# A mixture-of-experts kernel on eight cores: GpSimd issues the next expert's gate/up chunks earlier among the loads of a routed expert's down projection

## The edit

Of the four first gate/up chunks of the next expert, number 0 stays where it was. Numbers 1 and 2 are issued ahead of the down's third quarter (before: 1 between the third and the fourth, 2 after the fourth), and number 3 between the third and the fourth (before: after the fourth). No load, wait or buffer is added or taken away. It acts at positions 1 to 7.

```diff
             if nxt:
                 gather(e, nxt, 0)
                 gather(e, nxt, 1)
+            if pos < NE:
+                load_gu(e, pos + 1, 1)
+                load_gu(e, pos + 1, 2)
             load_down(e, pos, 2)
             if nxt:
                 gather(e, nxt, 2)
             if pos < NE:
-                load_gu(e, pos + 1, 1)
+                load_gu(e, pos + 1, 3)
             load_down(e, pos, 3)
             if nxt:
                 gather(e, nxt, 3)
-            if pos < NE:
-                load_gu(e, pos + 1, 2)
-                load_gu(e, pos + 1, 3)
```

## The program it belongs to

```python
# x: (1, 8192, 2048) f32
x = _layernorm(x + attention(x))          # 32 heads, window 1024, ALiBi
x = _layernorm(x + ffn(x))

def ffn(x):                               # 8 experts, top 2, D=2048, F=1408
    probs = softmax(x @ gate_w.T); w, ids = top_k(probs, 2); w /= w.sum()
    for each expert e:
        h = silu(x @ w_gate[e]) * (x @ w_up[e])
        routed += gates[:, e] * (h @ w_down[e])
    return routed + (silu(x @ sw_gate) * (x @ sw_up)) @ sw_down
```

## Baseline

| | |
|---|---|
| three timed runs, us | 2014.88, 2029.55, 2121.38 (median 2029.55) |
| profiled execution, us | 2015.62 |
| span of the slowest core in it, us | 2013.8 (cores 1980.0 to 2013.8) |
| TensorE busy | 1620.1 us, 80% |
| DMA queue of GpSimd | 76.0% of the 16 DMA engines' span |
| routed experts and their down, slowest core | about 1038 to 1888 us |
| chain of waits, whole span | PE 46%, DMA 23%, ACT 8%, issue 7%, DVE 6% |

### Its profile

One profiled execution on the slowest core, in us unless ns is written; L12 is line 12 of the kernel. 1 busy time (PEld: TensorE's weight loads), 2 busy tenths in 40 slices (PEclk: granted clock), 3 DMA queues, 4 the chain that ended last, 5 costly groups with the idle time before them and its releaser, 6 DMA issues.

```text
span 2013.8 us, 26864 instructions; the slowest of 8 cores (1980.0 to 2013.8 us)
## 1 busy us (share of the span) xinstructions
PE 1620.1 (80%) x11613; PEld 945.1 (47%) x11668; DVE 684.8 (34%) x942; ACT 583.7 (29%) x776; POOL 313.9 (16%) x428
## 2 busy tenths in 40 slices
PE   4989959999996987876578888877788788595885
PEld 1434425555552444332246564747465666453332
DVE  2545635666763545200012120112111211100276
ACT  1213338888882111000001112211222122120211
POOL 2200010000000000300101341235133422120000
PEclk9999979999998988887789988988899899797987
DMA  9799969999999946599769796888788769989662
GB/s 149 139 174 115 113 99 122 113 117 113 114 117 151 203 142 168 51 126 126 123 148 198 177 211 144 177 208 168 182 180 215 161 164 213 240 195 209 245 236 98
DMA packets 69078, 319.37 MB, mean 159 GB/s; under 512 B 31568, under 2 KB 31952, under 8 KB 42640
## 3 DMA queue, kind: packets, MB, share of 16 engines
q0 software_dynamic: 54864, 263.53, 76.0%
q1 hardware_dynamic: 14096, 54.12, 7.7%
HBM read 572.24 MB, written 108.26 MB: 338 GB/s over the span
## 4 chain that ended last, share of the span: by engine, by line
PE 46%; DMA 23%; ACT 8%; issue 7%; DVE 6%; another core or an unknown queue 6%; POOL 3%; POOLq 0%; SPq 0%; DVEq 0%; ACTq 0%
PE pd L1008 9%; ACT F L1119 7%; PE pQ L802 5%; PE pG L986 5%; PE AOps L875 5%; PE pU L994 4%; DMA guo<-wgu,spidx 4%; PE pc L896 4%; DMA wd<-wdn_b 4%; PE Sps L846 4%; DMA Ygt<-y1d,idxall 3%; DMA xown<-xt 2%; DMA wgu_b<-wgu 2%; DVE yk L1591 2%
## 5 line engine op out<-in xcount | busy, mean ns | idle before, releaser
L1119 ACT ACTIVATE F<-Sps 128x1024 bf16<-128x1024 f32 x288 | 288.4, 1023 | 54.4 <-PE Sps L853 54.4
L1141 ACT ACTIVATE gs<-pG 128x512 bf16<-128x512 f32 x143 | 85.4, 597 | 658.9 <-PE pG L986 422.8
L986 PE MATMUL pG<-ygT,gu 128*128 128x0 bf16 x1408 | 205.9, 309 | 68.9 <-DMA gu<-wgu 29.6
L1008 PE MATMUL pd<-wd,hT 128*128 128x0 bf16 x1408 | 231.5, 318 | 28.4 <-DMA wd<-wdn_b 26.8
L1562 DVE TENSOR_TENSOR hT<-gs,pU 128x512 bf16<-128x512 bf16 x88 | 60.5, 688 | 504.5 <-PE pU L994 495.1
L875 PE MATMUL AOps<-F,VA 128*128 128x512 bf16 (+3 forms) x768 | 174.4, 329 | 18.2 <-ACT F L1119 3.7
L986 PEld LDWEIGHTS pG<-ygT,gu 128*128 128x128 bf16 x1408 | 150.3, 110 | 76.9 <-DMA gu<-wgu 31.7
L846 PE MATMUL Sps<-QTA,KTA 70*128 70x512 bf16 (+3 forms) x768 | 173.8, 328 | 12.1 <-DMA QTA<-qx_b 12.1
L994 PE MATMUL pU<-ygT,gu 128*128 128x0 bf16 x1408 | 182.0, 286 | 0.0
L1008 PEld LDWEIGHTS pd<-wd,hT 128*128 128x128 bf16 x1408 | 109.0, 100 | 150.7 <-DMA wd<-wdn_b 27.7
L1153 ACT ACTIVATE Dsb<-pd 128x512 bf16<-128x512 f32 x176 | 96.6, 598 | 263.3 <-PE pd L1008 251.1
(11 more groups left out here) (199 smaller groups left out, 1681.6 us busy)
## 6 DMA issues: line engine op xcount, KB each, us to landing
gu<-wgu POOLq DMA_DIRECT2D x85, 1024.0 KB
wdn_b<-wdn POOLq DMA_DIRECT2D x32, 1408.0 KB, 47.3
wd<-wdn_b POOLq DMA_DIRECT2D x32, 1408.0 KB
wgu_b<-wgu POOLq DMA_DIRECT2D x14, 1024.0 KB, 50.5
gu<-wgu_b POOLq DMA_DIRECT2D x14, 1024.0 KB
wqT<-wqt POOLq DMA_DIRECT2D x8, 1024.0 KB, 47.3
woT<-wot POOLq DMA_DIRECT2D x16, 512.0 KB, 15.0
ACC<-xo SPq DMA_DIRECT2D x8, 1024.0 KB, 26.5
```

The source lines that it names most:

```text
L986: i = e.matmul(pG[v % 2][:].shape_from_register(cols), w[:, 128 * a:128 * (a + 1)], yT[:, CAP * a:CAP * (a + 1)].shape_from_register(cols) ...
L1008: i = e.matmul(pd[m % 3][:].shape_from_register(cols), h[fc][:, 128 * a:128 * (a + 1)], w[:, 512 * fc:512 * (fc + 1)] .shape_from_register ...
L1119: e.activation(F[G % 4][:], Sps[G % 2][:], AF.Exp).then_inc(s_ae, 1)
```

## Expected

TensorE and the GpSimd-fed DMA engines were taken to limit the routed stage in turns. Gains of 20 us, less 7 and 3, net about 10 us: 2012 us from a usual 2015 to 2030, 8 times in 10 between 1994 and 2032.

## Timing with the edit

The edit cost 0.70% of the run time.

The change made the kernel slower by 0.7%: the median is 2032.29 us (20 runs) against 2029.86 us (20 runs of the kernel before), and the ratio is 1.0070, 95% interval [1.0037, 1.0103]. In some runs the cores of one die are at a lower clock and the time is some per cent longer; ratios and means over the cores leave those runs out, medians hold them, and so the two medians lie closer together than the ratio says. The profiled pair lies further apart than the ratio (slowest core 2013.8 and 2046.7 us), so its sums overstate the metric; what it is good for is where the time went.

A forecast was written before the change was run, and what follows sets the result against it.

The forecast's parts named there:

- about 20 us of waits given back: Routed stage: shorter TensorE waits for gathers and gate/up chunks, 4 us each at positions 2 and 4, 6 each at 6 and 7.
- 7 us of new ones: Positions 1, 3 and 5: little or no DMA hole, so two chunks ahead of the third quarter add 2 to 3 us each.
- 8.8 us for two chunks: DMA queue: a chunk writes 1.05 MB; at the 238 GB/s of a full stretch two take 8.8 us.
- its case for a slower kernel: Third quarter's wait grows by 8.8 us at positions 1, 3, 5; lower clock after waits, half the gains: near 2040 us.
- It was to win 6 us: Position 7: 6 us of TensorE waits returned, as its successor is limited by DMA; the same was taken at position 6.
- The hole at position 2: DMA share 0.00 for 13 us while GpSimd waits for the first down quarter; two chunks of 8.8 us fit in.
- everything behind the fourth quarter would start up to 8.8 us sooner: Position 2: the over instance's down, scatters and gathers start up to 8.8 us sooner, which can return waits to TensorE.
- took off 3 us: All cores read the same memory, so a filled hole on one slows the others: 3 us off the gain.
- the third quarter at the even positions landed as before: At position 2 the two chunks fit in the 13 us hole, so the third quarter should land as before.

## Afterwards

### Why the prediction was wrong

The main cause of the outcome: at positions 1, 3, 5 and 7 the third down quarter's weights stand in GpSimd's DMA queue behind two gate/up chunks that are read as f32 and take 5.95 us each. At 1, 3 and 5 the chunks go out only 4 to 6 us ahead of these weights, and at 7 they go into a full queue. TensorE waits, and then runs the quarter at a lower clock. Those four third quarters took 62.5 us together instead of 35.4 (mean of the cores in the profiled pair): 20.8 us are longer waits, 7.6 us slower matmuls, and 1.3 us came off elsewhere in them. With the new order at the odd positions alone the kernel was slower by 0.85% [0.51, 1.19]. At the even positions alone two runs took 2002.11 and 2008.52 us, where the kernel before took 1998.74 to 2010.96 us (twelve runs).

The prediction had about 20 us of waits given back, at positions 2, 4, 6 and 7, against 7 us of new ones at 1, 3 and 5. Both terms failed:

- **The chunk's time was sized from the wrong rate.** The prediction took 8.8 us for two chunks, from their written bytes at 238 GB/s. Taken from one landing to the next of loads that were queued back to back (profile of the kernel after, experts 1 to 8), a chunk from f32 took 5.95 us (median of 78), one from bf16 3.0 us (15), and a down quarter, 1.4 MB from bf16, 4.3 us (63). Two f32 chunks are 11.9 us. Bytes written per second mix loads whose source is twice as wide with loads whose source is as wide; 238 GB/s is neither. The trace of the kernel before has the figure too: 5.88 us for an f32 chunk (median of 32 loads). At position 3 the gap before the first matmul of the third quarter followed: the chunks, issued at 1317.5 us, landed at 1327.3 and 1333.1, the down weights, issued at 1321.9, landed at 1336.9, and TensorE had stood for 6.31 us.
- **The cost at the odd positions was half seen.** The prediction named this wait and gave it 2 to 3 us each at positions 1, 3 and 5, 7 us together. As a mean of the cores the wait was 4.5, 5.8 and 4.8 us where there had been none, 15.1 together. The difference of 8 us is about three times the 3.1 us by which two chunks were sized too short. The prediction's sum gave nothing for the lower clock behind the wait, which stood only in its case for a slower kernel (near 2040 us): the 44 matmuls took 2.4, 2.3 and 1.8 us longer (means; on core 2 8.27 us instead of 5.44 at position 3, and 10.40 instead of 7.54 at position 5). In all, these three quarters took 6.3 to 7.6 us longer each, 20.2 together.
- **Why the hole was small at the odd positions was not seen.** The two chunks stand behind two gathers there, and GpSimd stood 7 to 9 us at the second. No run moves the chunks ahead of these gathers, so whether that would make the new order free is not shown.
- **Position 7 was put on the wrong side.** It was to win 6 us, since DMA limits the last expert. Its third quarter took 6.9 us longer (16.0 instead of 9.2): the wait was 7.3 us instead of 1.6, and the matmuls took 1.2 us longer. The two chunks were issued there at 1736 and 1737 us into a full queue and landed at 1769.9 and 1775.7, past the third quarter's issue at 1765.2. The idle spell of the kernel before was a short one between the end of that backlog and this issue; the prediction read a hole there from its neighbours and had no row of it.
- **The gain at the even positions did not come.** The hole at position 2 was real and was filled without harm: the third quarters of positions 2, 4 and 6 took 8.10, 8.34 and 7.49 us against 7.80, 8.67 and 7.97. The step that failed is that everything behind the fourth quarter would start up to 8.8 us sooner and that this would come back to TensorE. What stood behind was nearly nothing for the queue. On core 2 at position 2 the over instance's two down loads, 1.4 MB each as written, were issued at 1240 to 1242 us, and landed 0.17 us after one another; from 1247 to 1262 us the queue moved 1.1 MB in all (107 GB/s for 10 us and 8 GB/s for 5), so they moved next to nothing, as if that instance had no tokens here. So the queue ran dry sooner and the hole moved: in the fourth quarter of positions 2, 4 and 6 the DMA share was 1.03 to 1.05 before and 0.22 to 0.24 after, mean of the cores. The next loads can't use it, since they wait for TensorE to use up a chunk of the next expert. The first gather issued in position 3 went out at 1261.5 us, behind an f32 chunk that had been issued at 1260.6, when the chunk four before it was used up; the chunk landed at 1270.8 and the gather at 1272.1, though the queue had been nearly empty from 1257 to 1262 us (share 0.04). Waits for gathers on core 2 stayed at 21.0 and 22.5 us. Where DMA does limit, a little came back: the gate/up of positions 7 and 8 took 75.0 and 63.7 us from its first silu to its last, instead of 76.8 and 64.7, 2.8 us together, not 12.
- **A term that no run shows.** The prediction took off 3 us because cores that load more would slow each other. With the new order at the even positions alone, where the holes were filled, the mean of the cores was 1990.3 us against 1990.0, so such a cost can't be told from nothing.
- **What was right.** The idle time existed (though at position 2 the second chunk's buffer came free only 19 us before the third quarter's load, and GpSimd stood for 27), the third quarter at the even positions landed as before, and the wait at the odd positions is the mechanism of the prediction's case for a slower kernel. With the chunk's time taken from landing to landing it might have been the main case; that is an argument, not a measurement.
- **Not settled.** With the new order the first quarter at positions 4 and 6 takes 1.4 to 2.6 us longer (14.1 and 14.2 us against 11.5 and 12.7, from the start of the third-last silu to that of the quarter's last copy), at a lower granted clock (0.88 and 0.90 against 0.96 and 0.97). It goes with the order at these positions: with the new order at the even positions alone it was 13.6 and 14.4 us, at the odd ones alone 12.5 and 12.9, with one chunk ahead 13.5 and 13.3. How a chunk that loads in that quarter slows it is not shown. It costs more than the 1.3 us that the three even fourth quarters gained together (31.4 us instead of 32.7). And the profiled pair differs by 25.8 us at the end of the routed stage, the timed ratio by about 14 us (0.7% of 2030). The profiled run of the changed kernel was one of its longer ones (mean of the cores 2023.3 us, against 2016.0 over the 17 runs that count); the timed runs are the ones to go by.

### What to carry to other kernels

A hole in the DMA share can be filled at no cost only if the load put into it doesn't push back a load that somebody waits for. Take the load's own time, from one landing to the next and by its source type. Compare it with how long before the waited-for load it can be issued and with how early that load used to land, at each place where the code runs and not at one of them. What stands ahead of the new load in the issuing engine's order sets when it can go. One chunk of 6 us ahead cost nothing here, two cost 0.7%, and two of half the bytes nothing again. Ask also who waits for the work that comes early: if the next loads are held by buffers that the compute engine frees, the hole only moves.

### What was unexpected of the hardware

- An f32 load turned to bf16 on the way took twice as long as a bf16 one of the same written size: 5.95 against 3.0 us for 1 MB, so in this kernel a load's time goes by the bytes read. Worked out from the sizes, all three kinds read 340 to 350 GB/s (an estimate: 2.1 MB in 5.95 us, 1.05 MB in 3.0 us, 1.44 MB in 4.3 us). Two stretches with the same DMA share of 1.02 differ in GB/s as the bytes written do: 173 from 1321 to 1329 us while f32 chunks loaded, 275 from 1329 to 1337, where the bf16 down weights followed the second chunk.
- The direct weight loads of the one queue landed in the order of issue, at almost their full serial time: the down weights at position 3 landed 3.7 us after the second chunk, though issued 11 us before it landed. An indirect load could overtake: in position 2 one issued at 1202.5 us landed at 1216.8, and the chunk issued ahead of it at 1201.6 landed at 1217.9. The Trainium skill, "DMA: Bandwidth & Descriptors", section "Two DMAs through the same engine are not ordered", says that within one queue of one DMA engine descriptors start in order but are pipelined; the landings here fit that.
- The lower clock behind a wait can cost nearly as much as the wait itself: at position 5 on core 2 the wait was 3.06 us, and the matmuls behind it took 2.86 us longer (10.40 us instead of 7.54). As a mean of the cores it was less: 1.8 us behind a wait of 4.8.
